# Low parts of experts 13 and 14 on VectorE instead of GpSimd, in an eight-core decoder kernel

## The chip, the cores and the metric

The kernel runs on the 8 cores of one Trainium2 chip. Two cores share a batch element; every core runs the same program on its own tokens and exchanges nothing with the others. The time is device microseconds of the slowest core. Each core has five engines that are programmed apart and meet through semaphores: TensorE (PE, matrix products), VectorE (DVE), ScalarE (ACT), GpSimd (POOL) and SyncE (SP, here only DMA). Each engine takes its instructions strictly in the order in which they are written.

## What is computed

A decoder of two layers, with a layer norm behind each of its six blocks. The change touches the feed-forward experts of the first layer, and what the second layer does with their result:

```python
n2 = _layernorm(hs, ln2_w, ln2_b)
rw2 = _gating(n2.reshape(b * t, c), moe_sim, moe_gates, MIN_MOE).reshape(b, t, -1)
inter = jax.nn.gelu(jnp.einsum('btc,eci->btei', n2, w1), approximate=False)
moe_out = jnp.einsum('btei,eic,bte->btc', inter, w2, rw2)
return hs + moe_out
...
attn_out = quantum_circuit(xh).reshape(B, T, C)      # cumprod(cos(v)) per head of 16
x1 = layer_norm(x + attn_out, gamma1, beta1)
```

There are 8 experts; all of them are computed for all tokens, and the shares `rw2` are zero for those that a token does not use.

## The kernel before

Three functions follow each other: `front_half` (a scan layer and sparse attention), `experts_half` (expert attention, then the feed-forward experts), `memory_half` (the second layer). Each is a block of its own: all engines wait for each other at its end, and nothing of `memory_half` starts before the last engine has left `experts_half`.

The 512 tokens of a core's batch element are two units of 256. The 16 products "expert x unit" are numbered n = 0 to 15: n // 8 is the unit, n % 8 the expert. "Expert 13" is thus expert 5 of the second unit. The code writes every fp32 operand of TensorE as the sum of a high and a low part and takes three products for each (`split_product`, line 2054). For each n the work goes around the engines like this:

- TensorE, `hidden(n)`: 12 matmuls, tokens by the first matrix. It runs two numbers ahead: in the loop over n TensorE does `hidden(n + 2)`, then `mix(n)`.
- ScalarE, `hidden(n)` (lines 1669 and 1670): GELU twice, once into `gelu` (fp32; named `room` in the rows) and once into the high part (`inner[0]`; named `wqkv_high`, whose memory it uses). Both have two buffers, so it waits until `mix(n - 2)` has been read through. Behind n = 12 (`COSINES_AFTER`) ScalarE waits for the circuit's angles, loads the table of the sine, takes the cosines, and loads the table of GELU back.
- The low part, gelu minus high, 128 x 512, one `tensor_tensor`. For n in `POOL_LOW` GpSimd makes it (line 1597, counted by `inner_low`), for the others VectorE does (line 1877, counted by `inner_ready`). Its name in the rows is `wqkv_low`.
- TensorE, `mix(n)`: 12 matmuls with the second matrix, once the low part is there.
- VectorE, `mixed(n)` (line 1891): two `scalar_tensor_tensor` that add the result, weighed by the share, to the sum `xa`.

The order on VectorE is written out by hand. Its loop over n does: the low part of n + 1 unless GpSimd has it, some steps of the first circuit of `memory_half` (`CIRCUIT_STEPS`, first number), `mixed(n)`, some more of these steps (second number), and up to n = 9 a low part of another weight (line 1982). The circuit belongs to unit 0, whose experts end with n = 7; it is done here beside the second unit's experts. Behind n = 11 its steps are the running product of the cosines (line 2298, waits for ScalarE), the sum with the input (line 2315), the statistics of a layer norm (lines 1746 to 1752; a root on GpSimd, line 1560, follows), the centring (line 1959), the scaling (line 1966), and five short steps for the next angles (lines 2279 to 2287, 128 x 32). Behind the loop stands one more short product (`narrow_products`, `m_q` in the rows), and then the block ends.

A step of the circuit that the next one reads is followed by a wait of VectorE for its own end (`step`).

Of the kernel before, what the change touches and what calls it, by code (L numbers as in the profile page):

```python
# [52 lines left out]
E_, NTOP = 8, 2  # L53
# [47 lines left out]
COSINES_AFTER = 12  # L101
INNER_LEAD = 3
NORM_AFTER = 3
GATE_AFTER = 6
POOL_LOW = range(3, 2 * E_ - 1)
SPLIT_MEMORY, MEMORY_PIECES = 5, 1 + FC // 2
COSINES_AT = 5

# [1251 lines left out]
def experts_half(nc, a, keep, weights):  # L1360
# [4 lines left out]
    with ExitStack() as ctx:  # L1365
# [3 lines left out]
        def sem(name):  # L1369
            return ctx.enter_context(nc.semaphore("e_" + name))  # L1370

        def signal(name, per, start=0):
            return Signal(sem(name), per, start)

        def signals(name, per, start=0):
            return [signal(f"{name}{u}", per, start) for u in range(2)]
# [134 lines left out]
        resid_ready = signals("resid_ready", 1)  # L1511
        inner_ready = signal("inner_ready", 2 * E_ - len(POOL_LOW))
        inner_low = signal("inner_low_ready", len(POOL_LOW))
        dve_steps = Steps(sem("dve_steps"))
# [38 lines left out]
        def _(pool):  # L1553
            count = [0, 0]

            def root(u):

                count[u] += 1
                pool.wait_ge(var_ready[u].sem, count[u])
                pool.tensor_tensor(rstd[u][:, :], ve[u][:, :], neg_half[:, :], ALU.pow).then_inc(rstd_ready[u].sem, 1)  # L1560
# [13 lines left out]
            for p in range(1):  # L1574
                def residual(u):

                    pool.wait_ge(norm_ready[u].sem, norm_ready[u].at(p, 1))
                    pool.tensor_tensor(xa[u], xa[u], hs[u], ALU.add).then_inc(resid_ready[u].sem, 1)
# [13 lines left out]
                def hidden_low(some):  # L1592

                    for n in some:
                        f = plan[("inner", n)]
                        pool.wait_ge(f.read, f.at(p))
                        pool.tensor_tensor(inner[1][:, n % 2, :, :], gelu[:, n % 2, :, :],  # L1597
                                           inner[0][:, n % 2, :, :].bitcast(F32), ALU.subtract).then_inc(inner_low.sem, 1)
# [3 lines left out]
                residual(1)  # L1602
                hidden_low(range(POOL_LOW[0], NORM_AFTER + 2))
                root(1)
                hidden_low(range(NORM_AFTER + 2, E_ + 2))
                root(0)
                hidden_low(range(E_ + 2, POOL_LOW[-1] + 1))
                root(0)
# [119 lines left out]
        def _(dve):  # L1728
            for p in range(1):
# [144 lines left out]
                def hidden_low(n):  # L1874
                    f = plan[("inner", n)]
                    dve.wait_ge(f.read, f.at(p))
                    dve.tensor_tensor(inner[1][:, n % 2, :, :], gelu[:, n % 2, :, :],
                                      inner[0][:, n % 2, :, :].bitcast(F32), ALU.subtract).then_inc(inner_ready.sem, 1)
# [107 lines left out]
                for n in range(2, 2 * E_):  # L1986
                    if n + 1 < 2 * E_ and n + 1 not in POOL_LOW:
                        hidden_low(n + 1)
# [20 lines left out]
        def _(pe):  # L2009

            for p in range(1):
# [109 lines left out]
                def mix(n):  # L2121

                    ex = n % E_
                    if n in POOL_LOW:
                        pe.wait_ge(inner_low.sem, inner_low.at(p, n - POOL_LOW[0] + 1))
# [1081 lines left out]
```

## Time and profile before

| | us |
|---|---|
| median of 3 runs | 357.44 |
| lowest and highest of them | 356.51, 360.34 |
| the profiled execution, a fourth | 361.42 |
| its span (first to last instruction, slowest core, core 4) | 359.5 |
| spans of the other cores in it | 352.3 to 355.9 |

So 1.9 us of the profiled execution lie outside the span, and it is 4.0 us above the median. Times in the rows count from the span's start. On core 4 the feed-forward experts run from about 232 to 279.6, and `memory_half` from there to the end. A row of a timeline can hold several like instructions: its duration is then from the first's start to the last's end. Instructions of one engine overlap by some 0.1 us where nothing makes them wait.

### The profile page before, as it was taken

How to read it: one execution, taken by the hardware profiler on the slowest of the kernel's cores; microseconds unless marked ns; L12 is line 12 of the kernel's file. 1: busy time of each engine (PE TensorE's matmuls, PEld its weight loads, DVE VectorE, ACT ScalarE, POOL GpSimd, SP SyncE). 2: the span in 40 equal slices, each digit the busy share in tenths (PEclk: the TensorE clock that was granted, in tenths of full speed). 3: DMA queues.
4: the chain of work that ended last, by engine and by line, in shares of the span. 5: the costliest groups of instructions: out<-in, count | busy, mean ns of one | idle time of the engine just before them, and what ended most of it. 6: DMA issues, size and time to landing. Idle time of an engine off the chain costs nothing. (4 is left out here: it accounts for less than half of the span.)

```text
span 359.5 us, 5132 instructions; the slowest of 8 cores (352.3 to 359.5 us)
## 1 busy us (share of the span) xinstructions
PE 317.0 (88%) x1724; PEld 230.2 (64%) x1724; DVE 272.4 (76%) x708; ACT 163.0 (45%) x318; POOL 102.6 (29%) x114
## 2 busy tenths in 40 slices
PE   6699998999999898689999999999996767979973
PEld 2348974455655443379999754999995556545632
DVE  8889728979888657846876497968999788786652
ACT  1432549375566684060225225658574323475200
POOL 8321343700000000220555535152734221250020
PEclk9989686599999999965999999999999698999996
DMA  5809469200404000070054760300000000000000
GB/s 122 247 15 126 51 88 141 67 0 6 116 3 117 3 2 0 1 226 10 17 166 133 167 131 0 118 0 4 0 2 0 2 0 1 2 0 0 2 1 29
DMA packets 24914, 19.00 MB, mean 53 GB/s; under 512 B 6616, under 2 KB 22552, under 8 KB 24888
## 3 DMA queue, kind: packets, MB, share of 16 engines
q1 hardware_dynamic: 24312, 18.41, 23.2%
q10 hardware_dynamic: 576, 0.26, 0.4%
q8 instruction: 14, 0.23, 0.3%
q14 instruction: 12, 0.10, 0.1%
HBM read 15.13 MB, written 0.26 MB: 43 GB/s over the span
## 5 line engine op out<-in xcount | busy, mean ns | idle before, releaser
L983 DVE CUSTOM_DVE_ANT_0 bank<-bank,mask 128x512 f32<-128x512 f32 x64 | 43.1, 709 | 10.5 <-PE bank L1249 10.2
L1249 PE MATMUL bank<-k_stack,q_stack 128*128 128x512 f32 x64 | 29.3, 508 | 2.4 <-DVE mx L983 1.4
L1268 PE MATMUL bank<-q_stack,k_stack 128*128 128x512 f32 x64 | 26.6, 435 | 1.3 <-ACT e L779 0.9
L1006 DVE SCALAR_TENSOR_TENSOR probs<-e,cntT 128x512 f32<-128x512 f32 x30 | 20.3, 686 | 9.2 <-ACT e L779 9.1
L2482 POOL TENSOR_TENSOR m_rstd<-m_ve,m_neg_half 128x2 f32<-128x2 f32 (+1 forms) x9 | 7.6, 843 | 63.2 <-DVE m_ve L2638 40.6
L596 POOL TENSOR_TENSOR rstd<-ve,neg_half 128x4 f32<-128x4 f32 x2 | 2.1, 1056 | 80.8 <-DVE ve L846 80.8
L1584 POOL TENSOR_TENSOR e_w_low<-room,e_w_high 128x1024 fp32r<-128x1024 f32 x8 | 19.1, 2393 | 19.0 <-ACT e_w_high L1679 18.9
L2054 PE MATMUL bank<-wqkv_high,e_nT_high 128*128 128x384 f32 x64 | 23.8, 372 | 0.0
L2054 PE MATMUL bank<-wqkv_low,e_nT_high 128*128 128x384 f32 x64 | 23.3, 364 | 0.0
L2054 PE MATMUL bank<-wqkv_high,e_nT_low 128*128 128x384 f32 x64 | 23.1, 361 | 0.0
L774 ACT ACTIVATE probs<-bank 128x512 f32<-128x512 f32 x34 | 20.2, 596 | 6.1 <-PE bank L1268 5.0
L779 ACT ACTIVATE e<-bank 128x512 f32<-128x512 f32 x30 | 17.7, 597 | 10.9 <-PE bank L1268 10.7
L1597 POOL TENSOR_TENSOR wqkv_low<-room,wqkv_high 128x512 fp32r<-128x512 f32 x12 | 17.3, 1447 | 18.4 <-ACT wqkv_high L1670 18.4
L1829 DVE SCALAR_TENSOR_TENSOR e_acc<-bank,e_share,e_acc 128x384 f32<-128x384 f32 x28 | 16.2, 614 | 7.8 <-PE bank L2054 7.8
L1268 PEld LDWEIGHTS bank<-q_stack,k_stack 128*128 128x128 f32 x64 | 12.4, 193 | 15.2 <-issue 9.2
L1249 PEld LDWEIGHTS bank<-k_stack,q_stack 128*128 128x128 f32 x64 | 14.1, 229 | 10.9 <-DVE mx L983 5.6
L2054 PE MATMUL bank<-e_w_high,wqkv_high 128*128 128x256 f32 x64 | 18.6, 290 | 2.4 <-POOL wqkv_low L1597 1.3
L2054 PE MATMUL bank<-e_nT_high,e_w_high 128*128 128x256 f32 x64 | 18.1, 283 | 0.0
L2054 PE MATMUL bank<-e_nT_low,e_w_high 128*128 128x256 f32 x64 | 17.9, 280 | 0.0
L2054 PE MATMUL bank<-e_nT_high,e_w_low 128*128 128x256 f32 x64 | 17.9, 279 | 0.0
L2054 PE MATMUL bank<-e_w_high,wqkv_low 128*128 128x256 f32 x64 | 17.9, 279 | 0.0
L2054 PE MATMUL bank<-e_w_low,wqkv_high 128*128 128x256 f32 x64 | 17.9, 279 | 0.0
(398 smaller groups left out, 872.5 us busy)
## 6 DMA issues: line engine op xcount, KB each, us to landing
room<-in_L_ffn_w_dram SPq DMA_DIRECT2D x8, 512.0 KB, 4.1
q_stack<-wqkv_high SPq DMA_DIRECT2D x12, 128.0 KB, 5.7
k_stack<-wqkv_high SPq DMA_DIRECT2D x8, 128.0 KB, 5.4
room<-in_L_ffn_k_proj_dram SPq DMA_DIRECT2D x2, 512.0 KB, 7.0
m_fw_raw<-in_L_ffn_o_proj_dram SPq DMA_DIRECT2D x1, 1024.0 KB, 5.7
m_fw_raw<-in_L_attn_w2T_dram SPq DMA_DIRECT2D x1, 1024.0 KB, 5.2
ft<-in_xT_dram SPq DMA_DIRECT2D x1, 512.0 KB, 8.5
x<-in_x_dram SPq DMA_DIRECT2D x1, 512.0 KB, 11.8
```

Of the source, the lines that this page charges most:

```text
L596: pool.tensor_tensor(rstd[:, :, own], ve[:, :, own], neg_half[:, :].rearrange("p (k i) -> p k i", k=2), ALU.pow)\
L774: act.activation(probs[:, k % (2 * HG), :], f.ap[:, :], ACT.Exp).then_inc(f.read, 1)
L779: act.activation(e[:, w % AHEAD, :], f.ap[:, :], ACT.Exp).then_inc(f.read, 1)
L983: dve.tensor_tensor_reduce(f.ap[:, :], f.ap[:, :], mask[:, i, :], 1.0, TINY, ALU.add, ALU.max, mx[:, i, hd:hd + 1]).then_inc(f.read, 1)
L1006: dve.scalar_tensor_tensor(out=probs[:, k % (2 * HG), :], in0=e[:, weighed_before(k) % AHEAD, :], scalar=1.0, in1=cntT[:, t, :], op0=ALU.m ...
L1249: pe.matmul(f.ap[:, :], q_stacks[g][:, hd % HG, i * P:(i + 1) * P], k_stacks[g // 2][:, hd % HG, :], start=True, stop=True).then_inc(f.ful ...
L1268: pe.matmul(f.ap[:, :], k_stacks[g // 2][:, n, t * P:(t + 1) * P], q_stacks[g][:, n, :], start=not logged, stop=True).then_inc(f.full, 1)
L1584: pool.tensor_tensor(low, staged[n], high.bitcast(F32), ALU.subtract).then_inc(low_ready, 1)
L1597: pool.tensor_tensor(inner[1][:, n % 2, :, :], gelu[:, n % 2, :, :], inner[0][:, n % 2, :, :].bitcast(F32), ALU.subtract).then_inc(inner_l ...
L1829: ins = dve.scalar_tensor_tensor(out=acc[u][:, :, i, :], in0=own, scalar=part, in1=acc[u][:, :, i, :], op0=ALU.mult, op1=ALU.add)
L2054: ins = pe.matmul(out, lhsT[r], rhs[s], start=(n == 0 and m == 0), stop=(n == len(pairs) - 1 and m == 2))
L2482: pool.tensor_tensor(rstd[u][:, 0:cols], ve[u][:, 0:cols], w["neg_half"][:, 0:cols], ALU.pow)\
```

## The change

One number: the range of the low parts that GpSimd makes ends behind n = 12 rather than behind n = 14.

```diff
-POOL_LOW = range(3, 2 * E_ - 1)
+POOL_LOW = range(3, COSINES_AFTER + 1)
```

The two lengths that follow from it, of the signals `inner_ready` and `inner_low`, and the number that TensorE waits for in `mix(n)`, come from the same range.

VectorE, from the product of the cosines on, which stands in the iteration n = 12. `wqkv_low` is the low part of an expert, `room<-bank,e_share,room` is `mixed`, `room<-room,m_first` the running product, `e_acc<-room` the sum behind it:

```order
@@ -375,7 +375,9 @@
 L2310 MEMSET room 128x32
 L1891 SCALAR_TENSOR_TENSOR room<-bank,e_share,room 128x256 x4
+L1877 TENSOR_TENSOR wqkv_low<-room,wqkv_high 128x512
 L2298 SCALAR_TENSOR_TENSOR room<-room,m_first 128x512
 L1891 SCALAR_TENSOR_TENSOR room<-bank,e_share,room 128x256 x2
 L2315 TENSOR_TENSOR e_acc<-room 128x512
+L1877 TENSOR_TENSOR wqkv_low<-room,wqkv_high 128x512
 L1746 BN_STATS e_st<-e_acc 128x6 x2
 L1750 BN_AGGR e_mv<-e_st 128x2 x2
```

The low part of 13 now stands ahead of the running product, behind `mixed(10)` and `mixed(11)`; that of 14 stands between the sum and its statistics. Everything else on VectorE keeps its place.

GpSimd, at the end of the same block; `e_rstd` is a root for a layer norm:

```order
@@ -74,5 +74,5 @@
 L1597 TENSOR_TENSOR wqkv_low<-room,wqkv_high 128x512 x5
 L1560 TENSOR_TENSOR e_rstd<-e_ve,e_neg_half 128x2
-L1597 TENSOR_TENSOR wqkv_low<-room,wqkv_high 128x512 x5
+L1597 TENSOR_TENSOR wqkv_low<-room,wqkv_high 128x512 x3
 L1560 TENSOR_TENSOR e_rstd<-e_ve,e_neg_half 128x2
 L1365 UNCONDITIONAL_BRANCH
```

The last two of GpSimd's low parts are gone, and its last root follows the low part of 12. TensorE, ScalarE and SyncE have the same instructions in the same order; on TensorE the first matmul of `mix(13)` and of `mix(14)` waits for the other signal.

## Rows read from the trace of the kernel before

**Rows 1.** Page, part 1: busy us, share of the span and instructions of each engine

```profile
PE 317.0 (88%) x1724; PEld 230.2 (64%) x1724; DVE 272.4 (76%) x708; ACT 163.0 (45%) x318; POOL 102.6 (29%) x114
```

**Rows 2.** A stretch of core 4: from:to, length, then busy us and instructions of each engine, TensorE clock, DMA share, GB/s

```profile
268.60:279.64 11.04, 6.98 (x53) 6.17 (x52) 10.56 (x27) 5.39 (x11) 3.66 (x3) 1.00 0.00 0
```

**Rows 3.** Timeline of VectorE: start us, us, engine line, operation, out<-in, shape, count [idle before it]

```profile
266.79 1.85 DVE L1891 SCALAR_TENSOR_TENSOR room<-bank,e_share,room 128x256 f32<-128x256 f32 x4
268.56 1.21 DVE L2298 TENSOR_TENSOR_SCAN room<-room,m_first 128x512 f32<-128x512 f32 x1
269.81 0.88 DVE L1891 SCALAR_TENSOR_TENSOR room<-bank,e_share,room 128x256 f32<-128x256 f32 x2
270.60 1.45 DVE L2315 TENSOR_TENSOR e_acc<-room 128x512 f32<-128x512 f32 x1
272.08 0.75 DVE L1746 BATCH_NORM_STATS2 e_st<-e_acc 128x6 f32<-128x256 f32 x2
...
273.27 0.88 DVE L1891 SCALAR_TENSOR_TENSOR room<-bank,e_share,room 128x256 f32<-128x256 f32 x2
...
274.97 0.69 DVE L1877 TENSOR_TENSOR wqkv_low<-room,wqkv_high 128x512 fp32r<-128x512 f32 x1
275.58 0.87 DVE L1966 SCALAR_TENSOR_TENSOR room<-room,e_rstd,m_row_beta 128x256 f32<-128x256 f32 x2
...
277.46 1.85 DVE L1891 SCALAR_TENSOR_TENSOR room<-bank,e_share,room 128x256 f32<-128x256 f32 x4
279.35 0.29 DVE L2298 TENSOR_TENSOR_SCAN m_q<-m_cos,m_first 128x64 f32<-128x64 f32 x1
279.96 0.75 DVE L2633 BATCH_NORM_STATS2 m_st<-room 128x6 f32<-128x256 f32 x2 [0.32 <-PEq L1365]
...
288.86 0.69 DVE L2315 TENSOR_TENSOR m_hs<-room,m_angle 128x512 f32<-128x512 f32 x1
```

**Rows 4.** Timeline of ScalarE, the same columns

```profile
267.68 1.28 ACT L1694 ACT_TABLE_LOAD   x1
...
269.57 0.59 ACT L1670 ACTIVATE wqkv_high<-bank 128x512 fp32r<-128x512 f32 x1
...
270.52 0.61 ACT L1670 ACTIVATE wqkv_high<-bank 128x512 fp32r<-128x512 f32 x1
273.33 0.60 ACT L1669 ACTIVATE room<-bank 128x512 f32<-128x512 f32 x1 [2.21 <-PE bank L2054]
```

**Rows 5.** Timeline of GpSimd, the same columns

```profile
270.23 2.97 POOL L1597 TENSOR_TENSOR wqkv_low<-room,wqkv_high 128x512 fp32r<-128x512 f32 x2 [3.82 <-ACT wqkv_high L1670]
```

**Rows 6.** Timeline of TensorE, the same columns

```profile
271.56 0.39 PE L2054 MATMUL bank<-e_w_high,wqkv_high 128*128 128x256 f32 x1 [0.97 <-POOL wqkv_low L1597]
...
273.25 0.39 PE L2054 MATMUL bank<-e_w_high,wqkv_high 128*128 128x256 f32 x1
...
275.72 0.39 PE L2054 MATMUL bank<-e_w_high,wqkv_high 128*128 128x256 f32 x1 [0.83 <-DVE wqkv_low L1877]
...
280.12 0.64 PE L2946 MATMUL bank<-ident,m_q 128*32 128x128 f32 x12 [2.72 <-PEq L1365]
```

**Rows 7.** Low parts by line, VectorE's then GpSimd's: min/median/max ns, starts

```profile
L1877 DVE TENSOR_TENSOR wqkv_low<-room,wqkv_high x4: 680/687/693, 229.0 to 275.0; 128x512 fp32r<-128x512 f32 x4
...
L1597 POOL TENSOR_TENSOR wqkv_low<-room,wqkv_high x12: 1264/1392/1743, 236.3 to 271.5; 128x512 fp32r<-128x512 f32 x12
```

**Rows 8.** Chain that ended last, core 4 and then core 3: start us, us, what

```profile
279.96 0.76 DVE m_st L2633 x2
...
347.61 7.82 issue
...
345.07 6.27 issue
```

**Rows 9.** TensorE's clock (third column from the end) in 4 us stretches of core 4

```profile
282.00:286.00 4.00, 4.00 (x12) 3.33 (x12) 3.85 (x6) 1.60 (x5) 1.22 (x1) 0.50 0.01 4
...
350.00:354.00 4.00, 3.31 (x8) 2.26 (x8) 0.58 (x1) 0.00 (x0) 0.00 (x0) 0.63 0.00 0
```

## The prediction

> **What bounds the kernel now.** I began with the page's busy shares. TensorE is busy for 88% of the span and VectorE for 76%, GpSimd for 29% [rows 1]. Over the whole kernel that looks like a case for loading VectorE and sparing TensorE a wait. But the change touches one stretch of a few microseconds, so the shares were read again there, from the view of stretches: from 268.60, where VectorE comes to the first place of the change, to the end of the block at 279.64, VectorE is busy for 10.56 of 11.04 us and TensorE for 6.98 [rows 2]. There VectorE is the full engine, and TensorE is not.
>
> The timelines show the same step by step. VectorE goes from `mixed(10)` and `mixed(11)` at 266.79 to the last short product at 279.35 without a wait before any of its rows: the running product starts at 268.56, `mixed(12)` at 269.81, the sum at 270.60, the statistics at 272.08, `mixed(13)` at 273.27, the low part of 15 at 274.97, the scaling at 275.58, `mixed(14)` and `mixed(15)` at 277.46 [rows 3]. That product, 0.29 long, ends the block at 279.64; VectorE's next instruction is at 279.96, behind the meeting of all engines.
>
> TensorE meanwhile waits twice, and by name for what the change is about: 0.97 us for GpSimd's low part of 13, so that `mix(13)` starts at 271.56, and 0.83 us for VectorE's low part of 15 ahead of `mix(15)` at 275.72. But before its first work of the next block, at 280.12, it stands still for 2.72 us, until the block has ended [rows 6]. The two waits lie within that slack. Last I read the chain of waits: at 279.96 it is VectorE's statistics that lead on, so what delays VectorE here delays what follows [rows 8].
>
> **The change part by part.** I follow VectorE's row of instructions, since it ends the block.
>
> 1. *The low part of 13 has to wait for ScalarE.* It now stands right behind `mixed(11)`, where VectorE came at 268.56 [rows 3]. What it reads is not there yet: ScalarE is loading the GELU table back from 267.68 for 1.28 us, and the high part of 13 is written from 269.57 for 0.59, so until 270.16 [rows 4]. Nothing that ScalarE waits for has moved, so this stays. GpSimd could afford it: it began at 270.23 [rows 5]. VectorE stands from 268.56 to about 270.2: **+1.6 us**. Behind it are queued the running product, `mixed(12)` and line 2315, all of which had been ready.
> 2. *The two low parts themselves.* VectorE's four of this kind take 680 to 693 ns each [rows 7]; the next instruction starts 0.61 behind one (274.97 to 275.58) [rows 3]. I take 0.6 each: **+1.2 us**. Bounds: 0.6, and 0.7 where the next instruction waits for the end, so 1.2 to 1.4 for both.
> 3. *GpSimd falls silent.* The sum (line 2315) took 1.45 us while GpSimd's two low parts ran (270.23 for 2.97 us) [rows 3, 5]. The same operation in the same shape took 0.69 at 288.86 with GpSimd idle [rows 3]. With the two low parts gone from GpSimd it should take 0.69: **-0.75 us**. Bounds: nothing and 0.76. Nothing else is given back: `mixed(12)` and the running product take 0.88 and 1.21 there, and the change moves neither beside other work.
> 4. *The low part of 14* stands behind the sum. Its high part was ready at 270.52 + 0.61 = 271.13 [rows 4]; VectorE comes to it at about 273.5. No wait.
>
> The new times, by adding these up along VectorE's rows: low part of 13 at 270.2, running product 270.8, `mixed(12)` 272.0 (1.25 behind it, as now), sum 272.8, low part of 14 at 273.55, statistics 274.15. They started at 272.08, so VectorE is **1.6 + 1.2 - 0.75 = 2.05 us later**, say 2.1.
>
> Then I checked that no other engine makes it later still. `mix(13)` can start at 270.9 (low part 270.2 + 0.69), 0.65 earlier than now, and takes 1.7 (271.56 to 273.25 [rows 6]), so it ends at 272.6; `mixed(13)` is due at 275.35. The second matmuls of the block, `mix(14)`, start behind the low part at 274.3 rather than at 273.25, end at 276.0, and are read at 279.55. ScalarE's GELU of 15, at 273.33 now [rows 4] behind `mix(13)`, moves up to 272.7 and ends at 273.8, long before the low part of 15, which VectorE reaches at 274.97 + 2.1 = 277.05. `mix(15)` runs from 277.8 to 279.5 and is read at 280.45. GpSimd's last root is free to start as soon as the statistics are there, and it is wanted only behind the low part of 15. So TensorE gains 0.65 at `mix(13)`, loses 1.05 at `mix(14)` and 2.1 at `mix(15)`, and all of it lies beside VectorE's work. The block ends at 279.64 + 2.1 = 281.7.
>
> Behind it nothing takes the delay up: the next block opens with the statistics that lead the chain.
>
> The sum against the profiled execution: span 359.5 + 2.1 = 361.6, with the 1.9 outside it 363.5. The median of the runs is 4.0 below that execution; the delay does not hang on the difference. So **357.44 + 2.1 = 359.5 us**, 0.6% more. About 1% (3.6 us) is what a measurement of this kernel can tell from no change, so I expect no clear difference, on the slow side.
>
> The other view of the trade is what GpSimd takes for the same work: 1392 ns in the median against VectorE's 687 [rows 7]. The Trainium skill, GPSIMD Engine Reference, section "Engine selection", says to put elementwise work with two inputs on VectorE, since GpSimd is about half as fast. The trace agrees with the ratio (2.0), and by that rule alone the change would come out faster, the first rival below.
>
> **The rivals.**
>
> *A. TensorE is what binds, and gains.* Were VectorE's place in the order of no matter, `mix(13)` would start 0.65 earlier, `mix(14)` with it, and `mix(15)`, which waits for GELU of 15 behind `mix(13)`, at about 274.45 rather than 275.72, 1.3 earlier: 356.1 us. For it speak the wait of 0.97 with GpSimd's name on it and TensorE's 88%. Against it: 2.72 us of standing still at the block's end [rows 6], and no idle time in VectorE's rows [rows 3]. Point of decision: whether VectorE has work that is ready and stands behind the new low part. It has. 4%.
>
> *B. VectorE's delay as above, and TensorE's clock falls where it did not.* The granted clock was 1.00 up to the block's end [rows 2], and 0.50 from 282 to 286 [rows 9]: the lower of its two levels (1.2 GHz of 2.4), behind the standing still of 2.72 us. The change lengthens TensorE's waits before that, to 1.7 and 1.9 us. If the clock falls already there, `mix(15)` takes up to twice 1.7 and ends at 281.2 instead of 279.5; `mixed(15)` is due at 280.45, so 0.75 is lost. The other place is the tail: on core 4 the last wait of the chain was 7.82 us with the clock at 0.63 from 350 to 354, on core 3 it was 6.27 [rows 8, 9]. A kernel shifted by 2 us can meet that on its slowest core or not: 1.55. So 359.5 + 0.75 = 360.3, 361.1 with the tail, 361.8 with both. I take 361.2. Against it: the clock stayed at 1.00 through the waits of 0.97 and 0.83, and the long tail is as possible before the change as after it. 18%.
>
> The Trainium skill, TensorE: Matmul & The Clock Gate, section "HAM oscillation", warns that waits between short bursts of matmuls drop the clock again and again. It speaks for B. In the rows of before, the fall comes behind the longest of three waits.
>
> *C. The delay does not reach the end.* A transfer or another engine holds the next block back anyway, and the time stays at 357.4. For it: TensorE starts its first work of that block only at 280.12 [rows 6]. Against it: that work reads VectorE's last product, and VectorE goes over the block's end with a wait of 0.32 us for the other engines, no more [rows 3]. 8%.
>
> **How the numbers follow.** Forecast as worked out: 70%, its own range 358.5 to 360.8 (the sum of bounds is +2.05 to +3.0, where 3.0 is the sum without term 3 and with 0.7 for each low part, and a median of such runs lies some 1 us either way). B 18%, C 8%, A 4%. The range for 8 in 10 is 357.6 to 361.6: it leaves out A, half of C and the far end of B. Slower by over 1% (above 361.0): most of B and a little of the forecast, 0.18. Faster by over 1% (below 353.9): none of the cases reaches it, 0.02. Within 1%: 0.80.
>
> **What would show it.** In the changed kernel's VectorE timeline: a wait of 1.6 us for ScalarE's high part ahead of line 1877 near the end of the table load (term 1); that low part and the one of 14 at 0.69 each (term 2); line 2315 in this block at 0.69, not 1.45 (term 3); no wait ahead of the low part of 14 (term 4); and from the start of `mixed(10)` to the end of the short product 14.9 us, where it was 12.85 (266.79 to 279.64). TensorE: a wait of about 0.3 ahead of `mix(13)`, of 1.7 ahead of `mix(14)`, of 1.9 ahead of `mix(15)`. The forecast is wrong if VectorE enters the low part of 13 without a wait, if line 2315 stays at 1.45, or if what follows the block's end is shorter or longer than now.

## The result, and the profile after

| | before | changed | |
|---|---|---|---|
| median of 11 runs each, us | 357.99 | 361.15 | ratio 1.0095, 95% interval 1.0069 to 1.012 |
| forecast, us | | 359.5 (357.6 to 361.6) | +0.6% |
| span of the profiled execution, us | 359.5 (core 4) | 360.6 (core 6) | +1.1 |

The kernel became 0.95% slower by the ratio, about 3.4 us (the two medians are 3.2 apart), where 2.1 were forecast. The result is inside the stated range and just inside the 1%. But the prediction expected no clear difference, and the interval leaves out 1; and 361.15 lies outside the range of the likeliest case alone (358.5 to 360.8), whose 2.1 us were 1.3 too small. Some executions of any of these kernels come out some per cent longer, with a lower granted clock on the cores of a die; the ratios here, and the means over cores further down, leave them out. The two spans tell little: the slowest core of either execution came late to the stretch, for reasons that lie ahead of it (line 2310, the last step ahead of `mixed(10)`, starts at 266.67 and at 265.83 on them, and between 259.84 and 264.44 on the others). So the stretch is read inside one core.

The page of the changed kernel, part 1 [rows 1]:

```profile
span 360.6 us, 5133 instructions; the slowest of 8 cores (354.6 to 360.6 us)
...
PE 313.9 (87%) x1724; PEld 227.0 (63%) x1724; DVE 272.7 (76%) x710; ACT 162.9 (45%) x318; POOL 99.6 (28%) x112
```

VectorE has two instructions more and GpSimd two fewer; VectorE's busy time rose by 0.3 us, TensorE's fell by 3.1. The shares say nothing of a loss.

VectorE's timeline, changed kernel, core 6 [rows 3 for before], and behind it the one row of before from which the block is measured:

```profile
265.83 0.09 DVE L2310 MEMSET room<- 128x32 f32 x1
...
269.35 0.69 DVE L1877 TENSOR_TENSOR wqkv_low<-room,wqkv_high 128x512 fp32r<-128x512 f32 x1 [1.54 <-ACT wqkv_high L1670]
269.96 1.22 DVE L2298 TENSOR_TENSOR_SCAN room<-room,m_first 128x512 f32<-128x512 f32 x1
271.21 0.88 DVE L1891 SCALAR_TENSOR_TENSOR room<-bank,e_share,room 128x256 f32<-128x256 f32 x2
272.01 0.68 DVE L2315 TENSOR_TENSOR e_acc<-room 128x512 f32<-128x512 f32 x1
272.72 0.69 DVE L1877 TENSOR_TENSOR wqkv_low<-room,wqkv_high 128x512 fp32r<-128x512 f32 x1
273.33 0.75 DVE L1746 BATCH_NORM_STATS2 e_st<-e_acc 128x6 f32<-128x256 f32 x2
...
276.17 0.69 DVE L1877 TENSOR_TENSOR wqkv_low<-room,wqkv_high 128x512 fp32r<-128x512 f32 x1
276.78 0.87 DVE L1966 SCALAR_TENSOR_TENSOR room<-room,e_rstd,m_row_beta 128x256 f32<-128x256 f32 x2
...
278.67 1.85 DVE L1891 SCALAR_TENSOR_TENSOR room<-bank,e_share,room 128x256 f32<-128x256 f32 x4
...
281.17 0.75 DVE L2633 BATCH_NORM_STATS2 m_st<-room 128x6 f32<-128x256 f32 x2 [0.33 <-PEq L1365]
```

```profile
266.67 0.09 DVE L2310 MEMSET room<- 128x32 f32 x1
```

The low part of 13 waits 1.54 us with ScalarE's high part as the releaser. Line 2315 takes 0.68 where it took 1.45. The low part of 14, at 272.72, does not wait. From the start of line 2310 (the `MEMSET`) to the next block's first row it is 281.17 - 265.83 = 15.34 us; before it was 279.96 - 266.67 = 13.29. That is +2.05.

ScalarE's timeline there, and TensorE's behind it [rows 4, 6 for before]:

```profile
266.85 1.28 ACT L1694 ACT_TABLE_LOAD   x1
...
268.73 0.59 ACT L1670 ACTIVATE wqkv_high<-bank 128x512 fp32r<-128x512 f32 x1
```

```profile
270.10 0.39 PE L2054 MATMUL bank<-e_w_high,wqkv_high 128*128 128x256 f32 x1 [0.34 <-DVE wqkv_low L1877]
...
273.47 0.39 PE L2054 MATMUL bank<-e_w_high,wqkv_high 128*128 128x256 f32 x1 [1.69 <-DVE wqkv_low L1877]
...
276.92 0.39 PE L2054 MATMUL bank<-e_w_high,wqkv_high 128*128 128x256 f32 x1 [1.77 <-DVE wqkv_low L1877]
...
281.32 0.64 PE L2946 MATMUL bank<-ident,m_q 128*32 128x128 f32 x12 [2.73 <-PEq L1365]
```

The table load at 266.85 and the second GELU at 268.73 stand where they stood, counted from line 2310 (1.02 and 2.90 behind it, before 1.01 and 2.90). TensorE waits 0.34 ahead of `mix(13)`, 1.69 ahead of `mix(14)`, 1.77 ahead of `mix(15)`, and again 2.73 at the block's end.

So far the forecast. The rest stands at the kernel's end. The chain's last wait in the changed kernel, core 6, then TensorE's timeline, then the stretches (TensorE's clock in the third column from the end) [rows 2, 8, 9 for before]:

```profile
348.98 7.53 issue
```

```profile
340.35 7.93 PE L2920 MATMUL bank<-m_hidden,ident_bf 128*128 128x512 bf16 x36
349.80 0.66 PE L2927 MATMUL bank<-ident,m_x 128*128 128x128 f32 x4 [1.51 <-DVE m_x L2646]
351.13 3.26 PE L2934 MATMUL bank<-m_weffT,m_x5T 128*128 128x256 f32 x8 [0.67 <-ACT m_x5T L2562]
```

```profile
267.80:280.84 13.04, 7.00 (x53) 6.18 (x51) 11.02 (x29) 5.35 (x11) 0.69 (x1) 1.00 0.00 0
...
346.00:350.00 4.00, 2.49 (x13) 1.05 (x12) 2.80 (x9) 0.00 (x0) 0.70 (x1) 1.00 0.00 0
350.00:354.00 4.00, 3.33 (x12) 2.35 (x10) 0.00 (x0) 0.58 (x1) 0.00 (x0) 0.71 0.00 0
```

`L2920` are 36 matmuls whose only use is to keep TensorE's clock up; `L2927` is the last transpose, `L2934` the last product. The product took 3.26 us, at a granted clock of 0.71 from 350 to 354. On core 3 of the kernel before it took 1.99:

```profile
345.89 0.66 PE L2927 MATMUL bank<-ident,m_x 128*128 128x128 f32 x4 [1.51 <-DVE m_x L2646]
347.23 1.99 PE L2934 MATMUL bank<-m_weffT,m_x5T 128*128 128x256 f32 x8 [0.68 <-ACT m_x5T L2562]
```

The stretch of the product itself, on core 6 of the changed kernel and on core 3 of the kernel before:

```profile
351.13:354.39 3.26, 3.26 (x8) 2.13 (x8) 0.00 (x0) 0.00 (x0) 0.00 (x0) 0.59 0.00 0
```

```profile
347.23:349.22 1.99, 1.99 (x8) 1.43 (x8) 0.00 (x0) 0.00 (x0) 0.00 (x0) 1.00 0.00 0
```

The granted clock was 0.59 during the one and 1.00 during the other. The wait ahead of the transpose is 1.51 us in both. I worked the same three spans out of every core's timeline: from line 2310 to the next block, from there to the first `m_inner_low`, and the chain's last wait.

| | block, us | last wait: 6.27 on | longer on | line 2310 to the end, mean |
|---|---|---|---|---|
| before | 13.29 to 13.30 | 7 cores | 1 (7.82) | 91.35 on the 7, 92.83 on the one |
| changed | 15.33 to 15.34 | 0 cores | 8 (7.51 to 7.89, mean 7.66) | 94.83 |

2.04 of the 3.48 us between 91.35 and 94.83 lie in the block, 1.39 in the last wait, and 0.05 between them. Two causes, then, and only the first had been counted. In the profiled execution of before the slowest core was just the one with the long wait, so the two spans hide the second.

The profile is one execution of each kernel, but the span of every core is known for many more. Their mean over cores and executions is 356.2 us for the changed kernel (11 executions) and 353.0 to 353.3 for the kernel before in three sets of 16 to 27, so about 3.1 apart: more than the block's 2.0, as the traces say.

### The profile page after: what moved, and what is told of

Its sections match the earlier page's. It is cut to its first block and busy times, and to the rows that moved or that the text cites. A ratio compares the mean times of both kernels' runs of the same rounds, so it can differ in the third digit from the quotient of the medians.

```text
span 360.6 us, 5133 instructions; the slowest of 8 cores (354.6 to 360.6 us)
## 1 busy us (share of the span) xinstructions
PE 313.9 (87%) x1724; PEld 227.0 (63%) x1724; DVE 272.7 (76%) x710; ACT 162.9 (45%) x318; POOL 99.6 (28%) x112
## 5 line engine op out<-in xcount | busy, mean ns | idle before, releaser
L2054 PE MATMUL bank<-wqkv_high,e_nT_high 128*128 128x384 f32 x64 | 22.9, 357 | 0.0
L2054 PE MATMUL bank<-wqkv_low,e_nT_high 128*128 128x384 f32 x64 | 22.4, 349 | 0.0
L1597 POOL TENSOR_TENSOR wqkv_low<-room,wqkv_high 128x512 fp32r<-128x512 f32 x10 | 14.3, 1431 | 14.6 <-ACT wqkv_high L1670 14.6
```

The costliest lines, as they stand in the source:

```text
L2054: ins = pe.matmul(out, lhsT[r], rhs[s], start=(n == 0 and m == 0), stop=(n == len(pairs) - 1 and m == 2))
```

## The experiments

The runs go by the first letter of their label. All are made from the kernel before or from the changed one, and "block" is always the span from line 2310 to the next block's first row. The profile of each run has eight cores, and stage times of the same kernel repeat to some 0.02 us from core to core, so small terms are read there; the ratios are to the kernel before, run beside them on the same chip. b, e, i and m ran once, under the profiler, and have no ratio.

### a. Term 1: the wait for ScalarE

```diff
-                    if n + 1 < 2 * E_ and n + 1 not in POOL_LOW:
+                    if n + 1 < 2 * E_ and n + 1 not in POOL_LOW and n != COSINES_AFTER:
                         hidden_low(n + 1)
...
                     mixed(n)
+                    if n == COSINES_AFTER:
+                        hidden_low(n + 1)
```

> The changed kernel, with one call moved on VectorE: the low part of 13 stands behind mixed(12), so behind the running product and ahead of line 2315, instead of ahead of the running product. Theory (VectorE's row sets the block's end, and 1.6 us of the delay are its wait for ScalarE's high part of 13): the wait of 1.54 us is gone, since the high part is there by the time VectorE comes to it. From the start of line 2310 to the first row of the next block it takes 13.8 us, against 13.30 before the change and 15.34 after it: +1.2 for the two low parts, -0.75 for line 2315. Rival (the delay comes from TensorE, which waits longer ahead of mix(14) and mix(15)): the low part of 14 and that of 15 keep their places, so at least 15 us. On the tail (the last wait of the chain, 6.27 us on seven of eight cores before, 7.5 to 7.9 on all eight after): open; if what lengthened it is that the rest of the kernel comes 2 us later, it should be back near 6.3 with a delay of 0.5.

VectorE's timeline, core 4 of this kernel:

```profile
263.96 1.86 DVE L1891 SCALAR_TENSOR_TENSOR room<-bank,e_share,room 128x256 f32<-128x256 f32 x4
265.73 1.21 DVE L2300 TENSOR_TENSOR_SCAN room<-room,m_first 128x512 f32<-128x512 f32 x1
266.98 0.88 DVE L1891 SCALAR_TENSOR_TENSOR room<-bank,e_share,room 128x256 f32<-128x256 f32 x2
267.77 0.68 DVE L1877 TENSOR_TENSOR wqkv_low<-room,wqkv_high 128x512 fp32r<-128x512 f32 x1
268.37 0.69 DVE L2317 TENSOR_TENSOR e_acc<-room 128x512 f32<-128x512 f32 x1
269.09 0.69 DVE L1877 TENSOR_TENSOR wqkv_low<-room,wqkv_high 128x512 fp32r<-128x512 f32 x1
```

The wait is gone, and the two low parts and line 2315 stand close. The block is 13.69 to 13.72 on the eight cores: 1.63 less than in the changed kernel, 0.41 more than before. With the delay the long last wait went too: 6.26 to 6.27 on all eight. Time 358.21 us, ratio 0.9988 (0.994 to 1.0035). The work is that of the changed kernel, on the same engines; by the traces one call later in VectorE's order is worth nearly all of the loss: 1.63 of the block's 2.04 us, and the long last wait with it. TensorE's rival is out: the low parts of 14 and 15 kept their places.

### g and b. Terms 2 and 3: low parts, and GpSimd beside VectorE

```diff
-POOL_LOW = range(3, 2 * E_ - 1)
+POOL_LOW = range(3, 2 * E_ - 2)
```

> The kernel before, with the low part of 14 alone given to VectorE; that of 13 stays with GpSimd. Theory: no wait for ScalarE, since VectorE comes to it behind line 2315. Line 2315 still takes 1.45 us, as it starts while GpSimd makes the low part of 13. So the block is 13.30 + 0.6 = 13.9 us from line 2310, the tail 6.27 on most cores, and the ratio near 1.0015. Rival (GpSimd's second low part was what slowed line 2315): line 2315 at 0.7 and the block at 13.2.

VectorE's and GpSimd's timelines, core 5 of this kernel:

```profile
267.04 1.46 DVE L2315 TENSOR_TENSOR e_acc<-room 128x512 f32<-128x512 f32 x1
268.53 0.69 DVE L1877 TENSOR_TENSOR wqkv_low<-room,wqkv_high 128x512 fp32r<-128x512 f32 x1
269.14 0.75 DVE L1746 BATCH_NORM_STATS2 e_st<-e_acc 128x6 f32<-128x256 f32 x2
```

```profile
266.68 1.27 POOL L1597 TENSOR_TENSOR wqkv_low<-room,wqkv_high 128x512 fp32r<-128x512 f32 x1 [3.82 <-ACT wqkv_high L1670]
```

Line 2315 takes 1.46 with one instruction of GpSimd beside it, as with two. It starts 0.36 behind GpSimd's start and ends at 268.50, 0.55 behind GpSimd's end at 267.95, as if it stood until then. The statistics follow the low part by 0.61. The block is 13.85 to 13.88, as forecast (13.9); ratio 0.9995 (0.9962 to 1.0028). One low part on VectorE, nothing given back: +0.57.

The other way round, GpSimd was kept busy in the changed kernel:

```diff
                 hidden_low(range(E_ + 2, POOL_LOW[-1] + 1))
+                f = plan[("inner", 14)]
+                pool.wait_ge(f.read, f.at(p))
+                for k in range(2):
+                    pool.tensor_tensor(work[1][:, T:2 * T], work[1][:, T:2 * T], work[1][:, T:2 * T], ALU.subtract).then_inc(consts, 1)
+                    pool.wait_ge(consts, CONSTS + k + 1)
                 root(0)
```

> The changed kernel, and GpSimd does two tensor_tensor of 128x512 fp32 on scratch memory from the moment the high part of 14 is there, in front of its last root. Nothing reads their result. Theory (line 2315 took 1.45 us before the change because GpSimd's low parts ran beside it, and 0.68 after it because they are gone): line 2315 takes 1.4 to 2.0 us, and the stretch from line 2310 to the next block 16.1 to 16.7 instead of 15.34. Rival (it was shorter for another reason, such as its new neighbours on VectorE): line 2315 stays at 0.68 and the stretch at 15.34, or at most 0.3 more where the root comes late.

```profile
270.76 0.68 DVE L2320 TENSOR_TENSOR e_acc<-room 128x512 f32<-128x512 f32 x1
271.47 1.41 DVE L1882 TENSOR_TENSOR wqkv_low<-room,wqkv_high 128x512 fp32r<-128x512 f32 x1
272.81 0.74 DVE L1751 BATCH_NORM_STATS2 e_st<-e_acc 128x6 f32<-128x256 f32 x2
```

```profile
269.12 3.22 POOL L1611 TENSOR_TENSOR e_work<-e_work 128x512 f32<-128x512 f32 x2 [4.79 <-ACT wqkv_high L1675]
```

These are VectorE and GpSimd of core 0. I had named the wrong victim: line 2315 (here 2320) is at 0.68, and the low part of 14 behind it takes 1.41 instead of 0.69. Line 2320 began at 270.76, just as the first of GpSimd's two ended and 0.08 ahead of the second (270.84), so it was first; the low part of 14 came while the second ran. It is an instruction of the same kind, with two inputs from SBUF, and it ends at 272.88, 0.54 behind the end of GpSimd's second one (269.12 + 3.22 = 272.34), as in g. The block is 16.04 to 16.06 on three cores and 16.29 to 16.30 on five, where 16.1 to 16.7 were expected. The 0.7 on all eight is the longer low part. The other 0.25 is TensorE's: on the five cores its granted clock had fallen to 0.50 inside the block (on core 1 it was 1.00 up to 268.7 and 0.50 from 268.8), and `mixed(15)` waited for `mix(15)`, as here on core 1:

```profile
273.82 0.88 DVE L1896 SCALAR_TENSOR_TENSOR room<-bank,e_share,room 128x256 f32<-128x256 f32 x2 [0.35 <-PE bank L2059]
```

On the three others the clock was 1.00 through the block. The rival, a block of 15.34 to 15.64, is out.

The Trainium skill, SBUF — State Buffer, section "Who interferes with whom", says that a VectorE instruction with two inputs in SBUF stands against a GpSimd instruction that reads SBUF, and that one with at most one such input, outside the two-port modes, does not. The traces agree: 0.69 against 1.41 to 1.46 for `tensor_tensor`, and 0.88 for `mixed(12)`, which takes one of its inputs from PSUM, both in b with GpSimd at work nearly all through it and in the changed kernel without.

### h. The other direction

GpSimd makes the low part of 15 too, and the tail is mended as below.

```diff
-POOL_LOW = range(3, 2 * E_ - 1)
+POOL_LOW = range(3, 2 * E_)
...
-                hidden_low(range(E_ + 2, POOL_LOW[-1] + 1))
+                hidden_low(range(E_ + 2, 2 * E_ - 1))
                 root(0)
+                hidden_low(range(2 * E_ - 1, 2 * E_))
...
-            keep_clock("x5T", 36)
+            keep_clock("x5T", 42)
```

> The other direction, from the kernel before: GpSimd makes the low part of 15 too, behind its last root, and the 42 matmuls of the tail. Theory (VectorE's row ends the block): it loses one low part, 0.6 us, and may get up to 0.7 back by standing against GpSimd's work at lines 1959 and 1966, which both read two inputs from SBUF; mix(15) starts at most 0.3 later, which is hidden, as it is read 2 us after its end. The block 12.7 us from line 2310, 13.4 if the collision costs all of it; the ratio 0.995 to 1.0. Rival (TensorE's mix(15) sets the end): 13.5 or more.

```profile
270.82 0.87 DVE L1960 SCALAR_TENSOR_TENSOR room<-e_acc,e_mv,m_row_gamma 128x256 f32<-128x256 f32 x2
271.73 1.76 DVE L1967 SCALAR_TENSOR_TENSOR room<-room,e_rstd,m_row_beta 128x256 f32<-128x256 f32 x2
```

VectorE on core 3: the scaling (here line 1967) takes 1.76 for its pair instead of 0.87, since GpSimd makes the low part of 15 from 271.26 for 1.56. It loses 0.89 there and gains 0.61: the block is 13.58 to 13.59, 0.3 more than before. The number is the one that I had given to the rival, the mechanism is not: VectorE's last `mixed` follow the steps ahead of them without a wait for TensorE, and the collision alone makes up the sum, 13.29 + 0.89 - 0.61 = 13.57. Taking 0.6 us of work from the engine that ends the block made the block longer. The ratio, 0.9976 (0.9948 to 1.0004), holds the mended tail as well, and does not tell the kernels apart.

### d and f. The tail: is it the clock?

```diff
-            keep_clock("x5T", 36)
+            keep_clock("x5T", 42)
```

In the changed kernel:

> The changed kernel with 42 instead of 36 of the matmuls that keep TensorE's clock up ahead of the last transpose (line 2920, 0.22 us each, their result is not read); they end within the wait of 1.51 us that follows them. Theory (1.25 to 1.6 us of the change's cost are the last product at the lower clock, because TensorE stands still ahead of it): granted clock 1.00 through the last product, the last wait of the chain 6.3 us on all cores instead of 7.5 to 7.9, the time 1.2 us or more below the changed kernel, a ratio of 1.006 or less against the kernel before. Rival (the clock falls there whatever these matmuls do, or the last wait is long for another reason): 7.5 us and a ratio near 1.0095. If six more are more than fit, the transpose starts late and up to 0.2 us is lost.

TensorE's timeline at the end, core 2:

```profile
335.04 9.23 PE L2920 MATMUL bank<-m_hidden,ident_bf 128*128 128x512 bf16 x42
344.49 0.66 PE L2927 MATMUL bank<-ident,m_x 128*128 128x128 f32 x4 [0.22 <-DVE m_x L2646]
345.82 1.99 PE L2934 MATMUL bank<-m_weffT,m_x5T 128*128 128x256 f32 x8 [0.68 <-ACT m_x5T L2562]
```

The transpose waits 0.22 instead of 1.51, and the last product takes 1.99. The chain's last wait is 6.26 to 6.27 on all eight cores, the block still 15.33 to 15.35, and from line 2310 to the end it is 93.3 us, 1.5 less than in the changed kernel. Time 359.60, ratio 1.0007 (0.9958 to 1.0056), where 1.006 or less had been expected. The second cause is the clock at the last product, and these six matmuls take it away, at no cost that shows. The ratio is smaller than the traces explain: the block alone, still 2.04 us late, would make 1.0057. Those of a and c, measured beside it, also lie 0.2 to 0.4% under what their traces add up to. The mean over cores and executions is 354.6 us, 1.6 below the changed kernel's 356.2, as in the traces.

In the kernel before:

> The kernel before the change, with 42 instead of 36 matmuls that keep TensorE's clock up ahead of the last transpose. Theory: the block 13.30 as before, the last wait of the chain 6.27 on all cores and in every execution, which before the change was so on seven of eight. A gain of 1.5 us in those executions in which the slowest core has the long tail, none in the others: a ratio of 0.997 to 1.000. Rival (the extra matmuls delay the transpose): 1.0005 or more.

Block 13.29 to 13.31, last wait 6.26 to 6.27 on all eight. Ratio 0.9987 (0.996 to 1.0014): within what was expected, and no difference that can be told.

### c, e, i and m. The tail: why did the change bring it about?

VectorE works on scratch memory for some time, nothing reads it. In c it stands at the very end of the block, in e where the changed kernel waits:

```diff
+                def pad():
+                    for _ in range(2):
+                        step(dve.tensor_tensor(work[1][:, 0:T], work[1][:, 0:T], work[1][:, 0:T], ALU.subtract))
+                    step(dve.tensor_scalar(work[1][:, 0:T], work[1][:, 0:T], 1.0, None, ALU.mult))
+                    step(dve.tensor_scalar(work[1][:, 0:64], work[1][:, 0:64], 1.0, None, ALU.mult))
...
                 narrow_products(dve, step, tiles)
+                pad()
```

> The kernel before the change, and VectorE does about 2.1 us of work on scratch memory behind the last short product, at the end of the block. TensorE, ScalarE and GpSimd do all that they did in the experts, at the same times. Nothing reads the result. Theory X (the tail's longer wait comes from the rest of the kernel standing 2 us later against TensorE's earlier work): block +2.1, and the last wait of the chain 7.5 to 7.9 us on most cores instead of 6.27, as after the change; in all about +3.4 us, a ratio near 1.0095. Theory Y (it comes from the waits that the change puts between the last products of the experts): the last wait stays at 6.27 on most cores, +2.1 us, a ratio near 1.006.

> The kernel before the change, with the same 2.1 us of scratch work on VectorE, this time ahead of the running product, where the changed kernel waits and then makes the low part of 13. GpSimd still makes the low parts of 13 and 14. So VectorE's delay is that of the change, and TensorE has mix(13) and mix(14) early and waits longer ahead of mix(15) alone. Theory (what counts is how late the rest stands): the block 15.0 to 15.5 us from line 2310, a little less than 13.30 + 2.2 if line 2315 meets the end of GpSimd's work and not its middle, and the last wait of the chain long (7.5 to 7.9) on half of the cores or more, as with the work at the end. Rival (the change's own pattern of TensorE's waits makes the tail long): 6.27 on all cores but one.

```diff
+                    if n == COSINES_AFTER:
+                        pad()
                     for _ in range(CIRCUIT_STEPS.get(n, (0, 0))[0]):
                         next(beside, None)
```

The chain of core 2 in c, and VectorE of core 2 in e:

```profile
345.08 7.84 issue
```

```profile
268.38 1.14 DVE L1989 TENSOR_SCALAR e_work<-e_work 128x64 f32<-128x64 f32 x1
269.56 2.25 DVE L2306 TENSOR_TENSOR_SCAN room<-room,m_first 128x512 f32<-128x512 f32 x1
...
279.90 0.88 DVE L1891 SCALAR_TENSOR_TENSOR room<-bank,e_share,room 128x256 f32<-128x256 f32 x2 [0.34 <-PE bank L2062]
```

c: the block is 15.52 to 15.54, and with TensorE's work in the experts unchanged, four cores had a last wait of 7.75 to 7.94 and two 6.27 (the two left out are told of below). Time 360.78, ratio 1.0055 (1.0002 to 1.0107). That ratio is the one named for theory Y; its interval holds theory X's 1.0095 too, so it does not decide. The last waits do: Y had them at 6.27 on most cores, and X's were there on four cores of six. The mean over cores and executions, 356.3 us, is 3.2 above that of the kernel before measured beside it (353.1), more than the 2.2 of the block. So a delay alone can do it; the change's own waits are not needed.

e missed its block (16.78 to 16.85 for 15.0 to 15.5). The scratch work met GpSimd's low parts: a `tensor_scalar` of 64 columns took 1.14, and the running product 2.25 instead of 1.21. And `mixed(15)` waited 0.34 for TensorE, whose granted clock on core 2 was 1.00 up to 275.7, 11 us behind line 2310, and 0.50 from 275.8: the other half of rival B, as on five cores of b. Its last wait was 7.26 to 7.88 on four cores and 6.27 on four.

Two more sizes, 1.2 us behind the kernel before and behind the changed one:

> The kernel before the change, with 1.2 us of scratch work on VectorE behind the last short product of the block (one tensor_tensor and one tensor_scalar of 128x512). The block 14.5 us from line 2310. So far the last wait of the chain was long (over 7 us) on one core of eight at a delay of 0, on none at 0.4 and 0.57, and on all at 2.04. If a delay makes it long by itself, from some size on, 1.2 us should do it on some of the cores, by either reading; if only the change's own pattern did, on one at most.

> The changed kernel with the same 1.2 us at the same place: the block 16.5 us from line 2310, a delay of 3.2 against the kernel before. If any delay above some size makes the last wait long, it is long on all eight cores. If the lower clock comes in turns, so that a further shift takes the last product out of it again, it is 6.27 on some or all of the cores. The two readings of the 3.55 us delay (long on four of eight) speak for the second.

i: block 14.6 us; the last wait was 7.13 to 7.95 on three of six cores. m: block 16.6; 7.26 and 7.43 on two of eight, 6.26 or 6.27 on six.

All kernels with the 36 matmuls, in the order of their delay. Left out are two cores each of c and i. Their granted clock was 0.81 through the last 58 us of work, neither of the two levels seen elsewhere; there the matmuls ran right up to the transpose, the product took 2.39 and the last wait was 6.75 to 6.76.

| kernel | block later than before by, us | cores with a long last wait |
|---|---|---|
| before | 0 | 1 of 8 |
| a (low part of 13 behind `mixed(12)`) | 0.4 | 0 of 8 |
| g (only 14) | 0.6 | 0 of 8 |
| i | 1.3 | 3 of 6 |
| changed | 2.0 | 8 of 8 |
| c | 2.2 | 4 of 6 |
| b | 2.7 to 3.0 | 2 of 8 |
| m | 3.3 | 2 of 8 |
| e | 3.5 | 4 of 8 |

It is not "the later, the worse": all cores at 2.0, two at 2.7 to 3.0, two at 3.3, four at 3.5. The second reading of m's expectation is the one that came out. The granted clock falls and rises in turns behind the block, and on the cores with the short wait it falls too, only later: on core 3 of the kernel before it was 0.92 from 350 to 354, when the product had ended at 349.22. So what differs is whether a fall meets the last product. The changed kernel lay worst of the nine. What sets the turns, and why a delay of 2.0 us puts all eight falls onto the product, the runs don't show, and one profile of each kernel is thin for such counts. The 42 matmuls kept it away on all 32 cores of the four kernels that had them.

The Trainium skill, TensorE: Matmul & The Clock Gate, section "HAM oscillation", says that pauses between bursts of matmuls bring the clock down again. The traces agree in part: with the pause of 1.51 us the fall met the product on 8 of 8 cores of the changed kernel and 1 of 8 before, and with 0.22 on none of either; but most cores of the other kernels had the same 1.51 us and no fall there.

### k. One low part, where it fits

The experiments point to one low part on VectorE behind `mixed(12)`, where it does not wait, and where line 2315 behind it comes at the same moment as GpSimd's low part of 14. As in a, the call ahead of the running product is left out; the counts that GpSimd and TensorE use follow the new range:

```diff
-POOL_LOW = range(3, 2 * E_ - 1)
+POOL_LOW = (*range(3, COSINES_AFTER + 1), COSINES_AFTER + 2)
...
                     mixed(n)
+                    if n == COSINES_AFTER:
+                        hidden_low(n + 1)
...
-            keep_clock("x5T", 36)
+            keep_clock("x5T", 42)
```

> From the kernel before: the low part of 13 alone goes to VectorE, behind mixed(12), where it does not wait; that of 14 stays with GpSimd; and the 42 matmuls of the tail. VectorE gains line 2315 without GpSimd beside it (0.76) if it starts before GpSimd's low part of 14, which by the trace of before begins at 271.20, and it comes there at 271.21: a tie. If VectorE is first, the block is 13.15 from line 2310, since mixed(13) then follows the end of mix(13), 0.15 earlier than before; if GpSimd is first, 13.9. The time: a ratio of 0.997 to 1.001 against the kernel before, which no verdict will separate from it.

VectorE and GpSimd, core 3:

```profile
268.04 0.68 DVE L1877 TENSOR_TENSOR wqkv_low<-room,wqkv_high 128x512 fp32r<-128x512 f32 x1
268.64 0.69 DVE L2317 TENSOR_TENSOR e_acc<-room 128x512 f32<-128x512 f32 x1
269.36 0.75 DVE L1746 BATCH_NORM_STATS2 e_st<-e_acc 128x6 f32<-128x256 f32 x2
```

```profile
268.65 1.84 POOL L1597 TENSOR_TENSOR wqkv_low<-room,wqkv_high 128x512 fp32r<-128x512 f32 x1 [4.80 <-ACT wqkv_high L1670]
```

VectorE's sum starts at 268.64 and GpSimd's low part at 268.65. The two starts are within 0.01 us of each other on all eight cores, too near to tell an order, and on all eight the sum takes 0.68 to 0.69 and GpSimd's instruction 1.83 to 1.85, where 1.39 is the median of its kind [rows 7]: the tie went to VectorE. The block is 13.09 to 13.11, 0.2 less than before and the shortest of all; the last wait is 6.27 everywhere; from line 2310 to the end 91.0 to 91.3 us. Time 357.75, ratio 0.9975 (0.9945 to 1.0006). By the traces it is ahead of the kernel before by 0.2 us and by the tail where that is long, and well ahead of the changed one; against the kernel before the timing does not separate it.

## Why the prediction was right, and where it was not

- *VectorE's row ends the block.* Right. The delay of the block is 2.05 us, the forecast 2.05, and a showed it by moving one call on VectorE alone.
- *Term 1, the wait for ScalarE, +1.6.* Right: 1.54 in the trace, 1.63 by experiment a.
- *Term 2, two low parts, +1.2.* Right: 0.61 each in the timeline, and 0.57 for one alone in g.
- *Term 3, line 2315, -0.75.* Right: 0.68 for 1.45, -0.77. That GpSimd's work is the cause is shown by g (it stays at 1.46 with one low part beside it) and by b, on its neighbour.
- *Term 4, no wait ahead of the low part of 14.* Right.
- *TensorE's waits of 0.3, 1.7 and 1.9, all hidden.* 0.34, 1.69 and 1.77. Right; for the last the prediction's own times, 276.0 and 277.8, give 1.8.
- *"Behind it nothing takes the delay up", and nothing adds to it.* The first half is right, the second failed, and it is the step that made the forecast too small. I had carried the 2.05 us rigidly to the end and given the tail's clock 18% as part of rival B, because "the long tail is as possible before the change as after it". It was on one core of eight before and on eight of eight after. The term was missing from the sum, and measured it is 1.39 us on the mean of the cores. Why this delay made the long wait so common stays open.
- *Rival B.* Its tail half came about: worked out in its own way, 2.05 + 1.55 on 357.44 gives 361.0, and 361.15 was measured. That these two are so near is partly luck, as with more runs the kernel before is at 357.99 and the measured step is 3.2 to 3.4, not 3.6. B had been given 18%; the stated range held the result because it had room for B. Its other half, `mix(15)` at the lower clock, did not come about: the granted clock was 1.00 over the whole stretch from 267.80 to 280.84, as the first row of the stretches above shows. It did in e and on five cores of b; in b it cost 0.25 us, where B had put 0.75 on it.
- *Rival A.* Out: TensorE got `mix(13)` 0.62 earlier, counted from line 2310, and nothing came of it.
- *Rival C.* Out: the next block's first row moved by the full 2.05.

The rule of the Trainium skill, GPSIMD Engine Reference, section "Engine selection", which the prediction weighed, agrees with the traces in what one instruction costs (0.69 against 1.39 us in the median, 1.26 to 1.74), and by it alone the change would have gained. What the instruction cost in place was something else: 2.0 us of block for two of them in the changed order, 0.4 in the order of a.

## What to carry to other kernels

Before moving work to the faster engine, look at what stands behind it in that engine's order, and whether its input is there when the engine comes to it: an instruction of 0.7 us that waits 1.5 for its input costs 2.2 to all that is queued behind it, and a later place in the same order may cost nothing. Where a kernel keeps TensorE's clock up by spare matmuls ahead of a step that ends the chain, let them run up to that step, and when a change is costed, look at such a place as a term of its own, since a delay elsewhere can move a fall of the clock onto it. Two engines that meet at SBUF make a third term: look for two-input instructions of VectorE beside GpSimd's work before giving GpSimd more.

## What the runs showed of the hardware

- The clock's fall at the end came and went with delays of one or two us of work that ended 70 us earlier, and not in proportion: 0 of 8 cores at 0.6 us, 8 of 8 at 2.0, 2 of 8 at 3.3.
- A `tensor_scalar` of 128x64 with one input, on scratch memory, took 1.14 us beside GpSimd's low parts and 0.20 without them (c, at the block's end), and the running product 2.25 instead of 1.21.
- Which of two engines comes first decided over 0.7 us on VectorE: the sum took 0.68 when it started 0.08 ahead of GpSimd's instruction (b), 0.68 to 0.69 in a dead heat (k, all eight cores), and 1.46 when it started 0.36 behind (g). In g and b VectorE's delayed instruction ended 0.54 to 0.55 behind the end of GpSimd's.
- On two cores each of c and i the granted clock was 0.81 through the last 58 us of work, and the last product took 2.39 where it takes 1.99 at 1.00.
